# Graph attention on eight cores: every eighth block as plain fp32 on TensorE, and slots for VectorE's two-operand work

### Which function is being tuned?

```python
# x: 8192 x 256 fp32, adj: 8192 x 8192 of 0 and 1, W: 256 x 256, a1, a2: 256
h = x @ W.T
src, dst = h @ a1, h @ a2
e = leaky_relu(src[:, None] + dst[None, :], negative_slope=0.2)
e = where(adj == 0, -9e15, e)
attention = softmax(e, axis=1)
return layernorm(x + attention @ h, axis=-1)          # eps 1e-5
```

### Which lines change?

Blocks 7, 15, ... 63 (`WHOLE`) are no longer split: ScalarE writes their scaled `x` to `x_whole` (two slots of its own), and TensorE multiplies it with `w` directly in fp32, four matmuls instead of twelve; their `w_hi`, `w_lo` and their part of `x_hi`, `x_lo` fall away. VectorE now makes `x_lo` for the odd batches from 3 on (7 instead of 5), GpSimd for the others. VectorE's products (from batch 3 on) and its `x_lo` wait until GpSimd has finished the block before, and GpSimd waits until they are done before it goes on to its next `w_lo`. The products come two blocks earlier than before, and ScalarE's sums, scaling and rounding of a batch one block earlier.

```diff
--- before.py
+++ after.py
@@ -54,12 +54,17 @@
 QUAD = 4
 BATCH_ENDS = [2] + list(range(QUAD, BLOCKS + 1, QUAD))
 BATCHES = len(BATCH_ENDS)
+WHOLE = tuple(range(7, BLOCKS, 8))
+PARTS = tuple(b for b in range(BLOCKS) if b not in WHOLE)
+WHOLE_SLOTS = 2
+assert all(b + 1 in BATCH_ENDS for b in WHOLE)
 WARM_UPS = 3
 RING = 4
 X_RING = 2 * QUAD
 X_SLOTS = 2
 POOL_DST = (1,)
-VEC_LO = (4, 8, 12, 15, 16)
+VEC_LO = (3, 5, 7, 9, 11, 13, 15)
+ALONE_FROM = 3
 VEC_DST = tuple(m for m in range(BATCHES) if m not in POOL_DST)
 POOL_LO = tuple(m for m in range(BATCHES) if m not in VEC_LO)
 TAIL = 1
@@ -98,6 +103,7 @@
         x_hi = sb("x_hi", [P, X_RING, F], F32R)
         x_lo = sb("x_lo", [P, X_RING, F], F32R)
         x_work = sb("x_work", [P, X_SLOTS, QUAD, F])
+        x_whole = sb("x_whole", [P, WHOLE_SLOTS, F])
         dst = sb("dst", [P, BLOCKS])
         node_q = sb("node_q", [P, BLOCKS])
         node_v = sb("node_v", [P, BLOCKS])
@@ -227,13 +233,17 @@
 
             return x_work[:, m % X_SLOTS, 0:len(batch(m)), :]
 
+        def parted(m):
+
+            return sum(b not in WHOLE for b in batch(m))
+
         def x_blocks(m):
             return x_sb[:, batch(m)[0]:batch(m)[-1] + 1, :]
 
         def x_place(part, m):
 
             at = batch(m)[0] % X_RING
-            return part[:, at:at + len(batch(m)), :]
+            return part[:, at:at + parted(m), :]
 
         def wait_nodes(eng, b):
 
@@ -261,7 +271,38 @@
 
             eng.wait_ge(x_hi_ready, r * BATCHES + m + 1)
             wait_x_place(eng, r, m)
-            ops.tensor_tensor(x_place(x_lo, m), work(m), x_place(x_hi, m).bitcast(F32), ALU.subtract).then_inc(made, 1)
+            ops.tensor_tensor(x_place(x_lo, m), work(m)[:, 0:parted(m), :], x_place(x_hi, m).bitcast(F32),
+                              ALU.subtract).then_inc(made, 1)
+
+        def parts_made(r, b):
+
+            return r * len(PARTS) + sum(n <= b for n in PARTS)
+
+        def wait_w_free(eng, r, b):
+
+            g = r * BLOCKS + b - RING
+            if g < 0:
+                return
+            if g % BLOCKS in WHOLE:
+                eng.wait_ge(block_done, g + 1)
+            else:
+                eng.wait_ge(lo_ready, parts_made(g // BLOCKS, g % BLOCKS))
+            eng.wait_ge(summed, g + 1)
+
+        def wait_x_whole_free(eng, r, b):
+
+            n = r * len(WHOLE) + WHOLE.index(b) - WHOLE_SLOTS
+            if n >= 0:
+                eng.wait_ge(block_done, n // len(WHOLE) * BLOCKS + WHOLE[n % len(WHOLE)] + 1)
+
+        def x_dst_slot(b):
+
+            return {0: 2, 2: 3}.get(b) if b < QUAD else starts(b + 7)
+
+        def x_lo_slot(b):
+
+            m = starts(b + 1)
+            return m if m in VEC_LO else None
 
         def wait_product_used(eng, r, t):
 
@@ -339,11 +380,18 @@
         def pool_round(pool, r):
             x_lo_part(pool, nc.gpsimd, x_lo_pool, r, 0)
             for b in range(BLOCKS):
-                pool.wait_ge(hi_ready, r * BLOCKS + b + 1)
-                if made_before(r, b, RING) > 0:
+                if b not in WHOLE:
+                    pool.wait_ge(hi_ready, parts_made(r, b))
+
+                if r == 0 and x_dst_slot(b) is not None and x_dst_slot(b) >= ALONE_FROM:
+                    pool.wait_ge(x_dst_vec, VEC_DST.index(x_dst_slot(b)) + 1)
+                if x_lo_slot(b) is not None:
+                    wait_x_lo(pool, r, x_lo_slot(b))
+                if made_before(r, b, RING) > 0 and b not in WHOLE:
                     pool.wait_ge(block_done, made_before(r, b, RING))
-                nc.gpsimd.tensor_tensor(w_lo[:, b % RING, :], w[:, b % RING, :],
-                                        w_hi[:, b % RING, :].bitcast(F32), ALU.subtract).then_inc(lo_ready, 1)
+                if b not in WHOLE:
+                    nc.gpsimd.tensor_tensor(w_lo[:, b % RING, :], w[:, b % RING, :],
+                                            w_hi[:, b % RING, :].bitcast(F32), ALU.subtract).then_inc(lo_ready, 1)
                 m = starts(b + 1)
                 if m in POOL_LO:
                     x_lo_part(pool, nc.gpsimd, x_lo_pool, r, m)
@@ -395,22 +443,27 @@
             elif m >= X_SLOTS:
                 wait_x_lo(act, r, m - X_SLOTS)
             for k, b in enumerate(batch(m)):
-                last = nc.scalar.activation(work(m)[:, k, :], x_sb[:, b, :], ACT.Copy, scale=node_v[:, b:b + 1])
+                if b in WHOLE:
+                    wait_x_whole_free(act, r, b)
+                    to = x_whole[:, WHOLE.index(b) % WHOLE_SLOTS, :]
+                else:
+                    to = work(m)[:, k, :]
+                last = nc.scalar.activation(to, x_sb[:, b, :], ACT.Copy, scale=node_v[:, b:b + 1])
             last.then_inc(x_scaled, 1)
 
         def act_x_hi(act, r, m):
 
             act.wait_ge(x_scaled, r * BATCHES + m + 1)
             wait_x_place(act, r, m)
-            nc.scalar.copy(x_place(x_hi, m), work(m)).then_inc(x_hi_ready, 1)
+            nc.scalar.copy(x_place(x_hi, m), work(m)[:, 0:parted(m), :]).then_inc(x_hi_ready, 1)
 
         def dst_after(b):
 
 
             if b in (0, 2):
                 return [(b // 2 + 1, range(len(batch(b // 2 + 1))))]
-            halves = ((4, range(QUAD // 2)), (3, range(QUAD // 2, QUAD)))
-            return [(starts(b + ahead), half) for ahead, half in halves if b >= QUAD and starts(b + ahead)]
+            halves = ((5, range(QUAD // 2)), (4, range(QUAD // 2, QUAD)))
+            return [(starts(b + ahead), half) for ahead, half in halves if b >= 3 and starts(b + ahead)]
 
         def act_round(act, r):
             if r == 1:
@@ -426,7 +479,7 @@
                     nc.scalar.copy(w_hi[:, 0, 0:BANK], w[:, 0, 0:BANK]).then_inc(first_hi_ready, 1)
                     act.wait_ge(w_ready, 1)
                     nc.scalar.copy(w_hi[:, 0, BANK:ROWS], w[:, 0, BANK:ROWS]).then_inc(hi_ready, 1)
-                else:
+                elif b not in WHOLE:
                     act.wait_ge(w_ready, r * BLOCKS + b + 1)
                     if made_before(r, b, RING) > 0:
                         act.wait_ge(block_done, made_before(r, b, RING))
@@ -435,10 +488,10 @@
                 if r == 0:
                     for m, part in dst_after(b):
                         act_dst(act, m, part)
-                m = starts(b + 1) if b < QUAD else starts(b + 2)
+                m = starts(b + 1) if b < QUAD else starts(b + 3)
                 if m is not None:
                     act_scale_x(act, r, m)
-                m = starts(b + 1)
+                m = starts(b + 1) if b < QUAD else starts(b + 2)
                 if m is not None:
                     act_x_hi(act, r, m)
 
@@ -507,9 +560,7 @@
 
             wait_nodes(dve, b)
             wait_adj(dve, 0, b)
-            if b >= RING:
-                dve.wait_ge(lo_ready, b + 1 - RING)
-                dve.wait_ge(summed, b + 1 - RING)
+            wait_w_free(dve, 0, b)
             nc.vector.scalar_tensor_tensor(w[:, b % RING, :], row_ps[:, :], node_q[:, b:b + 1],
                                            adj_block(b).bitcast(U32), ALU.max, ALU.min).then_inc(w_ready, 1)
 
@@ -527,8 +578,7 @@
 
             wb = w[:, b % RING, :]
             wait_adj(dve, 2, b)
-            dve.wait_ge(lo_ready, BLOCKS + b + 1 - RING)
-            dve.wait_ge(summed, BLOCKS + b + 1 - RING)
+            wait_w_free(dve, 1, b)
             link(nc.vector.tensor_scalar(wb, row_ps[:, :], dst[:, b:b + 1], None, ALU.add))
             link(nc.vector.scalar_tensor_tensor(wb, wb, SLOPE, wb, ALU.mult, ALU.max))
             link(nc.vector.tensor_tensor(wb, wb, row_max, ALU.subtract))
@@ -557,13 +607,18 @@
                     vec_first_weights(dve)
                 else:
                     vec_weights(dve, b)
-                if starts(b) in VEC_LO:
-                    x_lo_part(dve, nc.vector, x_lo_vec, r, starts(b))
                 if b >= 1:
                     vec_sums(dve, r, b - 1)
-                m = 2 if b == 0 else starts(b + 5)
+
+                m = x_dst_slot(b)
                 if r == 0 and m is not None:
+                    if m >= ALONE_FROM:
+                        dve.wait_ge(lo_ready, parts_made(0, b - 1))
                     x_dst_product(dve, nc.vector, x_dst_vec, m)
+                m = x_lo_slot(b)
+                if m is not None:
+                    dve.wait_ge(lo_ready, parts_made(r, b - 1))
+                    x_lo_part(dve, nc.vector, x_lo_vec, r, m)
             vec_sums(dve, r, BLOCKS - 1)
 
         def vec_finish(dve, r, g, norm):
@@ -693,16 +748,30 @@
                                         start=(first and b == 0), stop=(final and b == BLOCKS - 1))
             return last
 
+        def pe_whole_block(pe, r, b, halves):
+
+            pe.wait_ge(w_ready, r * BLOCKS + b + 1)
+            pe.wait_ge(x_scaled, r * BATCHES + batch_of(b) + 1)
+            for h in halves:
+                for f in range(FK):
+                    last = nc.tensor.matmul(acc[:, h, f, :],
```

(13 more changed lines are left out.)

### Where does the old version spend its time?

How to read it: one execution, slowest core, us unless ns; L and a number is a source line. 1 busy time by engine, 2 the same in 40 slices (tenths; PEclk the granted TensorE clock), 3 DMA queues, 4 the chain that set the end, 5 groups by cost and what they waited for, 6 DMA issues and landing times.

```text
span 243.4 us, 2852 instructions; the slowest of 8 cores (240.4 to 243.4 us)
## 1 busy us (share of the span) xinstructions
PE 207.9 (85%) x844; PEld 155.9 (64%) x844; DVE 218.9 (90%) x199; ACT 150.8 (62%) x326; POOL 199.3 (82%) x83
## 2 busy tenths in 40 slices
PE   4754979899997979799979898999899899999950
PEld 3513757678575858586748676775577685868840
DVE  0049999999999999999999999999999999999481
ACT  2064988493779484845885766738693945735460
POOL 0054999999799999997999999997999997977200
PEclk9999799999999999999999999999999999999996
DMA  3999999999989596734655564625573620000023
GB/s 78 261 357 323 325 328 334 320 345 317 329 232 297 212 295 226 231 112 129 215 174 175 170 177 143 201 86 166 182 231 111 194 71 3 0 0 0 3 86 98
DMA packets 14295, 45.87 MB, mean 188 GB/s; under 512 B 1856, under 2 KB 4416, under 8 KB 13376
## 3 DMA queue, kind: packets, MB, share of 16 engines
q1 hardware_dynamic: 14272, 45.62, 58.9%
HBM read 44.57 MB, written 1.05 MB: 187 GB/s over the span
## 4 chain that ended last, share of the span: by engine, by line
issue 40%; POOL 35%; PE 11%; DMA 5%; SPq 3%; DVE 3%; ACT 1%; POOLq 0%; DVEq 0%
POOL w_lo L345 34%; PE acc L691 9%; DMA adj_sb<-adj 5%; SPq L283 2%; POOL x_lo L264 1%; DVE res L588 1%; PE sum_ps L726 1%; PE row_ps L726 1%; PE sum_ps L742 1%; DVE bn L616 1%; DVE w L513 1%; SPq L287 0%; ACT res L478 0%; SPq L303 0%; ACT w_hi L433 0%
## 5 line engine op out<-in xcount | busy, mean ns | idle before, releaser
L345 POOL TENSOR_TENSOR w_lo<-w,w_hi 128x1024 fp32r<-128x1024 f32 x64 | 170.4, 2689 | 11.5 <-PE acc L691 6.4
L433 ACT CAST w_hi<-w 128x1024 fp32r<-128x1024 f32 x63 | 65.9, 1046 | 66.7 <-DVE w L513 65.3
L691 PE MATMUL acc<-w_hi,x_hi 128*128 128x512 f32 x256 | 71.9, 402 | 15.2 <-POOL x_lo L264 10.8
L548 DVE SCALAR_TENSOR_TENSOR sum_ps<-w,node_v,sum_ps 128x1024 f32<-128x1024 f32 x63 | 80.3, 1274 | 0.1
L513 DVE SCALAR_TENSOR_TENSOR w<-row_ps,node_q,adj_sb 128x1024 f32<-128x1024 f32 x63 | 80.1, 1272 | 0.0
L691 PE MATMUL acc<-w_lo,x_hi 128*128 128x512 f32 x256 | 72.1, 403 | 5.9 <-POOL w_lo L345 5.7
L691 PE MATMUL acc<-w_hi,x_lo 128*128 128x512 f32 x256 | 69.6, 394 | 0.0
L691 PEld LDWEIGHTS acc<-w_hi,x_hi 128*128 128x128 f32 x256 | 46.6, 189 | 32.7 <-POOL x_lo L264 15.1
L691 PEld LDWEIGHTS acc<-w_lo,x_hi 128*128 128x128 f32 x256 | 46.3, 189 | 25.1 <-POOL w_lo L345 16.7
L691 PEld LDWEIGHTS acc<-w_hi,x_lo 128*128 128x128 f32 x256 | 48.6, 190 | 10.6
L257 DVE TENSOR_TENSOR x_work<-x_sb,dst_vec 128x1024 f32<-128x1024 f32 (+1 forms) x16 | 43.4, 2712 | 2.1 <-DMA x_sb<-x 2.1
(11 more groups left out here) (54 smaller groups left out, 68.3 us busy)
## 6 DMA issues: line engine op xcount, KB each, us to landing
adj_sb<-adj SPq DMA_DIRECT2D x64, 512.0 KB, 4.9
x_sb<-x SPq DMA_DIRECT2D x7, 1024.0 KB, 11.0
rows_t<-x_rows_t SPq DMA_DIRECT2D x2, 512.0 KB, 9.7
x_sb<-x SPq DMA_DIRECT2D x2, 512.0 KB, 10.0
res<-x_rows SPq DMA_DIRECT2D x1, 1024.0 KB, 22.5
out<-res SPq DMA_DIRECT2D x4, 256.0 KB, 2.3
w_nat<-W SPq DMA_DIRECT2D x1, 256.0 KB, 2.8
w_t<-W_t SPq DMA_DIRECT2D x1, 256.0 KB, 19.8
```

The costliest lines, as they stand in the source:

```text
L345: nc.gpsimd.tensor_tensor(w_lo[:, b % RING, :], w[:, b % RING, :], w_hi[:, b % RING, :].bitcast(F32), ALU.subtract).then_inc(lo_ready, 1)
L433: nc.scalar.copy(w_hi[:, b % RING, :], w[:, b % RING, :]).then_inc(hi_ready, 1)
L548: made = nc.vector.scalar_tensor_tensor(sum_ps[:, :], w[:, b % RING, :], v, sum_ps[:, :], ALU.mult, ALU.add)
L691: last = nc.tensor.matmul(acc[:, h, f, :], x_part[:, b % X_RING, f * P:(f + 1) * P], w_part[:, b % RING, h * BANK:(h + 1) * BANK], start=( ...
```

### How fast was the old version?

| what | value |
|---|---|
| time, median of 3 runs | 245.07 us (244.05 to 246.0) |
| the profiled execution, slowest of 8 cores, first to last instruction | 243.4 us (cores 240.4 to 243.4) |
| busy: TensorE, VectorE, ScalarE, GpSimd | 207.9, 218.9, 150.8, 199.3 us |
| between 40 and 200 us, of each 20 us: VectorE busy | 20.00 in every stretch |
| same stretches: GpSimd busy | 18.48 to 20.00 |
| same stretches: TensorE busy, granted clock | 17.49 to 19.14, 1.00 |
| DMA share, 18 to 80 us; 100 to 180 us | 0.94 to 1.01; 0.52 to 0.56 |
| VectorE's product `x_work<-x_sb,dst_vec`, 16 of them | 43.4 us, mean 2.71 us |
| VectorE's `x_lo`, 5 of them | 11.5 us, mean 2.29 us |
| GpSimd's `w_lo`, 64 of them | 170.4 us, mean 2.69 us |
| GpSimd's `x_lo`, 10 of four blocks | 23.9 us, mean 2.39 us |

### What happened to the run time?

Faster: a run takes 1.7% less time than it did.

The kernel after takes 241.47 us (240.53 to 241.77), the kernel before 245.14 us (244.05 to 246.0): a ratio of 0.983, interval 0.981 to 0.986. The prediction's 239 us (233 to 247) was a little low.

What follows compares the result with a forecast made beforehand. The prediction took VectorE and GpSimd together as the bound, GpSimd setting the pace; 11.2 + 4.8 + 4.8 + 3.75 = 24.5 us per eight blocks against some 25.3, saving some 6 us: 239 us, range 233 to 247.

Steps and rivals of the forecast that it cites:

- GpSimd set the pace: Loop before the change: four w_lo, one x_lo and one product give 12.9 us per four blocks, some 25.3 us per eight.
- 3.9 forecast from the busy time of a 256-column pass: TensorE, whole block: sixteen 256-column lengths at 3.9 / 16 us each, 3.9 us, against 2.7 us for a split block.
- that does not bind: TensorE in the loop: seven split blocks and one whole make 23 us per eight blocks, under 24.5, with little slack.
- the part of four blocks with its slot: GpSimd between slots: four w_lo and a three-block x_lo, 11.2 us against VectorE's 9.5, plus a slot of about 1.25 us.
- the two parts of two blocks: Over each of the two pairs of blocks VectorE has 4.8 us, GpSimd 4.7 or less; a slot of about 1.25 us comes on top.
- The gain in the middle: Loop: six to seven groups of eight blocks were to save about 0.8 us each.
- The start: First blocks of the loop: the prediction's sum of savings, some 6 us, has no term for them.
- The end: Last eight blocks: about 1 us was to be saved there.
- The way to the other side: Slots: lateness of ScalarE or TensorE stops both engines; 0.5 us lost at each of 22 gives 250 us; slower 0.12.
- 3.75 us per eight blocks: Loop after the change: three slots of about 1.25 us in which GpSimd stands still, added to the time of eight blocks.

### Why was the prediction near, and what it did not see?

**The main cause.** Whole blocks made the kernel faster, and the slots took most of that back. A slot is a place where VectorE waits, ahead of an operation with two operands in SBUF, until GpSimd has finished its `w_lo`, and GpSimd then waits until the operation is done; with the slots came `x_lo` of the odd batches on VectorE and earlier places for the products. With whole blocks alone the kernel took 229.6 us, a ratio of 0.933 to the kernel before; with the slots and what came with them alone 248.1 us, a ratio of 1.007; with both, as in the change, 241.5 us, 0.983. The time of the whole change hides a gain of 16 us and a loss of 12 us. Taken out of the change, the waits alone brought the ratio from 0.983 to 0.973, all `x_lo` on GpSimd alone to 0.953, both together to 0.945; the rest, to 0.933, lies at the start, where the products have their earlier places. So the largest part of the loss is the `x_lo` moved to VectorE, and not the waits.

**Why whole blocks help.** Before, GpSimd set the pace: 12.9 us for four `w_lo`, an `x_lo` and the time that VectorE's product takes from it. The prediction said so and put eight blocks at 25.3 us, though twice 12.9 is 25.8; they took 25.6. A whole block has no `w_lo`; eight blocks with one of them took 23.1 us. GpSimd then has gaps, and VectorE's products meet it less: 1.77 us each on average instead of 2.71, with no wait written. A whole block cost TensorE 3.44 us from start to start (3.9 forecast from the busy time of a 256-column pass) against 2.72 split, so eight blocks are 7 x 2.72 + 3.44 = 22.5 us for TensorE; as forecast, that does not bind after the change (24.9 us), but with whole blocks alone it nearly does.

**Why the slots cost.** Per eight blocks, in the middle of the loop: 23.08 us without waits and with every `x_lo` on GpSimd; 24.22 with one `x_lo` per eight blocks on VectorE, which is that operation's 1.13 us, since VectorE had no idle time; 24.91 with the waits as well. With every `x_lo` on GpSimd but the waits kept, it is 23.56. So the moved `x_lo` costs 1.1 to 1.35 us per eight blocks and the waits 0.5 to 0.7, over the six such groups from block 8 to block 56 some 11 us; the start costs about 3 us more than with whole blocks alone, and the end gives 1.2 us back. A slot can save VectorE at most the rest of GpSimd's running instruction, and with whole blocks at most one product in eight blocks lost that, 1.6 to 1.8 us. For it the slot holds GpSimd for 1.39 us, three times in eight blocks (1.13 to 1.15 of it is the operation, 0.25 the hand-over), and holds VectorE until GpSimd has caught up:

```profile
POOL w_lo L393 <- issue: 34.0, 13, 3.7
...
DVE x_work L267 <- POOL w_lo L393: 14.3, 7, 2.7
```

These two lines are from the waits of the kernel after (total us, times, longest): 14.3 us in seven waits of VectorE, two each, which is the part of eight blocks in which GpSimd has four `w_lo` and an `x_lo`; and 34 us in which GpSimd stands. Of these, six times 1.39 us are slots; the other seven times, 3.67 us each, are a slot and the whole block beside it, and there a full `x_lo` of 2.4 us finds room: with every `x_lo` on GpSimd and the waits at the products kept, the four blocks around the whole one took 10.84 us instead of 12.21.

The Trainium skill, "SBUF — State Buffer", section "Who interferes with whom", has a VectorE instruction with two SBUF inputs contend with a GpSimd instruction that reads SBUF, for a lock that one of them holds and the other waits for; the order of issue decides which. The traces agree: the same product takes 1.21 us or 3.34 us before, GpSimd's full `x_lo` takes 2.39 us before, and 3.36 us with whole blocks alone where a product of VectorE goes ahead of it, and VectorE's operations with one operand in PSUM stay at 1.27 to 1.28 us on average in the kernels before and after and with whole blocks alone.

**The prediction's terms.** It summed eight blocks to 24.5 us: the part of four blocks with its slot was put at 12.45 us and measured 12.70, the two parts of two blocks at 6.05 each and measured 6.05 and 6.16; 24.91 in all. A slot takes GpSimd 1.39 us, not 1.25. The gain in the middle was therefore 4.2 us instead of about 5. The start was left out of the sum and is the step that failed most: VectorE passes from block 1 to block 8 in 24.6 us instead of 22.2, as an `x_lo` of VectorE, a wait of 2.7 us for `w_lo` and one of 1.35 us for the buffer of a product now lie there. The end gained 2.1 us where 1 was forecast; there VectorE runs 4.6 us ahead of before, but TensorE was busy for all of the 19.5 us up to its turning of the sums. In sum 3.7 us were gained instead of 6; the time came this near because the end gave more than forecast while the start and the middle gave less, which is partly luck.

**The way to the other side** that the prediction named, 0.5 us lost at each of 22 slots (there are 21: fourteen products and seven `x_lo`), did not come: the hand-over at a slot costs GpSimd 1.39 us for an operation of 1.13 to 1.15, about 0.25 us. What the prediction did not ask is what the change's two parts give alone. It charged the slots 3.75 us per eight blocks as a price of the change and never compared that with the 1.6 to 2.1 us that each avoided collision is worth, once GpSimd is no longer the bound.

**What stays open.** With whole blocks alone three products in four fall exactly between two instructions of GpSimd, on all eight cores. The trace suggests why: from one product to the next VectorE has eight operations of 1.19 us, 9.5 us, and GpSimd four full instructions of about 2.35 us, 9.4 us, so two engines that have met once meet again at a boundary; after a three-block `x_lo` of 1.86 us GpSimd is ahead, stands inside its next `w_lo`, and the product takes 2.79 us. No run shifted this phase, so it is argued and not shown. Of the 3.4 us that the new places cost at the start, 1.7 are two waits for a buffer and 1.5 longer products; no run moved one of the two alone.

### What carries over to other kernels?

When a change relieves the engine that sets the pace and also adds an order between two engines, price each part alone: the relief may already remove the collisions that the order is meant to avoid. A slot that keeps two engines apart costs the hand-over (here 0.25 us of GpSimd) and the wait to reach it (here 1.93 us of VectorE, once in eight blocks), so it pays only where the time lost inside the instruction is longer than that, on the engine that is then the bound. And before moving work from a full engine to another, look where the first one will stand idle after the change: here the `x_lo` moved to VectorE at 1.1 us or more per eight blocks would have fitted into GpSimd's 3.7 us of idle time.

### What did the runs show of the hardware?

A written wait ahead of an instruction gained nothing over the wait inside it here: with the slots and no whole block a product took 1.32 us instead of 2.71, and eight blocks took 25.57 us instead of 25.61. A plain fp32 block of four matmuls with 512 columns took TensorE 3.44 us from start to start at a granted clock of 1.00 (2.4 GHz), recorded as eight passes that start 0.43 us apart, against 2.72 us for the twelve fp32r matmuls of a split block: splitting saved TensorE a fifth of its time, and cost ScalarE 1.05 us for `w_hi` and GpSimd 2.4 us for `w_lo` per block.
